# Three stage beginnings of an eight-stage kernel reordered: the 16-head loads, the quantized stage, the latents' queries

### What is the reference?

```python
x = x + L1_xattn(layernorm(x), ctx, ctx, mask, Wq, bq, Wk, bk, Wv, bv, Wo, bo)   # 16 heads of 8, masked
...
x = x + L2_xattn(layernorm(x), ctx, w_q, w_k, w_v, w_o)                          # 16 heads of 8, no mask, no bias
x = x + L2_ffn(layernorm(x), w1, b1, w2, b2)                                     # quantized
x = x + L3_xattn(ctx, layernorm(x), mask, ...)                                   # x are the latents

def L2_ffn(x, w1, b1, w2, b2):          # fix(t) = round(t * 256) / 256
    h = fix(x @ w1 + b1)                # 128 -> 512
    y = interp(h, 33 points on [-4, 4], exact GELU at the points)
    h = fix(where(h > 4, h, where(h < -4, 0, y)))
    return fix(h @ w2 + b2)             # 512 -> 128
def L3_xattn(...):                      # 8 heads of 64
    q = l2norm(layer_norm(latents) @ Wq) * q_scale
    k = l2norm(layer_norm(concat(x, latents)) @ Wk) * k_scale
    ...
```

### What was edited?

1. In a 16-head stage the norm of x now runs inside the stage's function. Weights, mask and contexts 0 and 1 are loaded, and constants set on GpSimd, in the norm's own block. Projection, splitting and storing of the queries go into the long block, in four chunks. The first chunk is stored ahead of the others. The work buffers of the queries and masks share memory with buffers of the loop.
2. The quantized stage loads its weights in the norm's block, keeps two copies of each work buffer, and runs chunk c+1's first part beside chunk c's second part. GpSimd's two steps go to VectorE, two of VectorE's to ScalarE.
3. In the latents' queries, pair g is scaled before the sums of squares of pair g+1 are taken. Context 1 is normalized after the first batch's squares and no longer ahead of the first batch.

```diff
-def attention_16_heads(nc, s, a, layer, masked, biased):
+def attention_16_heads(nc, s, a, layer, masked, biased, norm):
...
+        def load_first(sp):
+            sp.dma_start(wq[:, :], a[f"{layer}_WqT"]).then_inc(weights_loaded, 16)
...
+            for b in range(2):
+                sp.dma_start(ctx_T[b][:, :, :], a["ctx_T"][b].rearrange("d (t p) -> d t p", t=KT))\
+                    .then_inc(ctx_loaded[b], 16)
...
+        def set_first(pool):
+            nc.gpsimd.memset(wo_quad[:, :, :], 0.0).then_inc(zeroed, 1)
...
+            nc.gpsimd.memset(keys[0][KQ:KS, :, :].bitcast(F32), 1.0).then_inc(ones_set, 1)
+            for n in range(NQ):
+                nc.gpsimd.memset(queries[n][KQ:KS, :, :].bitcast(F32), 1.0).then_inc(ones_set, 1)
...
+            nc.gpsimd.memset(keys[1][KQ:KS, :, :].bitcast(F32), 1.0).then_inc(ones_set, 1)
+
+        norm(on_sync=load_first, on_pool=set_first, squares=heads_out[:, 3, :])
...
         @block.sync
...
+            store_terms(0, 1)
             if masked:
+                sp.wait_ge(masks_stored, 48)
+                sp.wait_ge(q_product, NCH)
                 load_valid(0)
-            load_context(0)
+            sp.wait_ge(terms_stored, 48)
             load_terms(0)
             load_terms(1)
-            load_context(1)
+            store_terms(1, NCH - 1)
             move_keys(0)
...
         @block.gpsimd
-            for n in range(NKB):
-                nc.gpsimd.memset(keys[n][KQ:KS, :, :].bitcast(F32), 1.0).then_inc(ones_set, 1)
...
             for b in range(B):
                 for n in range(2):
                     take_keys_lo(b, n)
                 spread_queries(b)
+                if b == 0:
+                    nc.gpsimd.memset(keys[2][KQ:KS, :, :].bitcast(F32), 1.0).then_inc(ones_set, 1)
+                    pool.wait_ge(ones_set, NQ + 5)
...
-def quantized(nc, s, a):
+def quantized(nc, s, a, norm):
...
+            pe.wait_ge(weights, 64)
+            hidden(0)
+            for c in range(NCH):
+                if c + 1 < NCH:
+                    hidden(c + 1)
+                output(c)
...
+            scale(0)
+            beyond(0)
+            for c in range(NCH):
+                if c + 1 < NCH:
+                    scale(c + 1)
+                cell_ends(c)
+                if c + 1 < NCH:
+                    beyond(c + 1)
...
-        @block.gpsimd
-        def _(pool):
-            with pool.Fori(0, NCH) as c:
-                pool.wait_ge(ends, c * 2 + 2)
-                nc.gpsimd.tensor_tensor(y1[:, :, :], y1[:, :, :], y0[:, :, :], ALU.subtract).then_inc(sloped, 1)
-                pool.wait_ge(sloped, c * 2 + 1)
-                pool.wait_ge(step, 1 + c * STEPS + 5)
-                nc.gpsimd.tensor_tensor(y1[:, :, :], y1[:, :, :], clamped[:, :, :], ALU.mult).then_inc(sloped, 1)
...
+            find_cells(0)
+            find_rests(0)
+            for c in range(NCH):
+                if c + 1 < NCH:
+                    find_cells(c + 1)
+                join(c)
+                if c + 1 < NCH:
+                    find_rests(c + 1)
+                add_output(c)
...
@@ the latents' queries, ScalarE and VectorE
-                    for g in range(PAIRS):
-                        if g + 1 < PAIRS:
-                            square(g + 1)
+                    square(1)
+                    root(0)
+                    root(1)
+                    nc.scalar.activation(lat_hi[:, :], latents[:, :], ACT.Copy).then_inc(rounded, 1)
+                    for g in range(2, PAIRS):
+                        take(g - 2)
+                        square(g)
                         root(g)
...
                     reduce(0)
+                    reduce(1)
                     for g in range(PAIRS):
-                        if g + 1 < PAIRS:
-                            reduce(g + 1)
+                        if g >= 2:
+                            reduce(g)
                         scale(g)
...
             normalize(0)
-            normalize(1)
             take_context(0)
...
-                if b >= 0 and b + 2 < B:
+                if b + 2 < B:
                     normalize(b + 2)
```

More of the change, by code:

```diff
@@ L919, in attention_16_heads @@
         acc, inv = sb("acc", [D, 4 * SQ]), sb("inv", [D, 4 * SQ])
+        q, q_hi, q_lo = heads_out[:, 0, :], heads_out[:, 1, :].bitcast(F32R), heads_out[:, 2, :].bitcast(F32R)
+        if masked:
+            mask_i, valid_all = k_full[0:B, :].bitcast(I32), heads_out[0:B, 3, 0:SK]
+            neg_all = [k_hi[0:B, :], k_lo[0:B, :]]
         ones_set, products, scratch_dve, scratch_act = (
@@ L929, in attention_16_heads @@
             sem(n) for n in ("probs_made", "probs_used", "acc_taken", "normed"))
+        weights_loaded, mask_loaded, quads_loaded, zeroed, cut, prep, q_product, q_made, q_split = (
+            sem(n) for n in ("weights_loaded", "mask_loaded", "quads_loaded", "zeroed", "cut", "prep", "q_product",
+                             "q_made", "q_split"))
+        q_hi_made = sem("q_hi_made")
+        terms_stored, masks_made, masks_stored = (sem(n) for n in ("terms_stored", "masks_made", "masks_stored"))
@@ new lines, in attention_16_heads @@
+        N_COLUMNS, N_QUADS = 3 if biased else 0, 8 if biased else 4
+        ALL_WEIGHTS = 16 * (3 + N_COLUMNS)
+        def load_first(sp):
+            sp.dma_start(wq[:, :], a[f"{layer}_WqT"]).then_inc(weights_loaded, 16)
+            sp.dma_start(wk[:, :], a[f"{layer}_WkT"]).then_inc(weights_loaded, 16)
+            sp.dma_start(wv[:, :], a[f"{layer}_WvT"]).then_inc(weights_loaded, 16)
+            if masked:
+                sp.dma_start(mask_i, a["mask_T"]).then_inc(mask_loaded, 16)
+            for b in range(2):
+                sp.dma_start(ctx_T[b][:, :, :], a["ctx_T"][b].rearrange("d (t p) -> d t p", t=KT))\
+                    .then_inc(ctx_loaded[b], 16)
+            sp.wait_ge(zeroed, 6)
+            if biased:
+                for column, name in ((bias, "bo"), (bias_q, "bq"), (bias_k, "bk")):
+                    sp.dma_start(column[:, :], a[f"{layer}_{name}"]).then_inc(weights_loaded, 16)
+            for j in range(4):
+                sp.dma_start(wo_quad[32 * j:32 * j + DK, :, :], a[f"{layer}_WoT"][j]).then_inc(quads_loaded, 16)
+                if biased:
+                    sp.dma_start(bv_quad[32 * j:32 * j + DK, :], a[f"{layer}_bv"][j]).then_inc(quads_loaded, 16)
@@ new lines, in set_first @@
+        def set_first(pool):
+            nc.gpsimd.memset(wo_quad[:, :, :], 0.0).then_inc(zeroed, 1)
+            nc.gpsimd.memset(bv_quad[:, :], 0.0).then_inc(zeroed, 1)
+            nc.gpsimd.memset(bias[:, :], 0.0).then_inc(zeroed, 1)
+            nc.gpsimd.memset(bias_q[:, :], 0.0).then_inc(zeroed, 1)
+            nc.gpsimd.memset(bias_k[:, :], 0.0).then_inc(zeroed, 1)
+            nc.gpsimd.memset(head_mask[:, :], 1.0).then_inc(zeroed, 1)
+            pool.wait_ge(zeroed, 6)
+            nc.gpsimd.affine_select(out=head_mask[:, :], in_=head_mask[:, :], compare_op=ALU.is_ge, fill=0.0,
+                                    base=0, pattern=[[-DK, H16]], channel_multiplier=1).then_inc(cut, 1)
+            pool.wait_ge(cut, 1)
+            nc.gpsimd.affine_select(out=head_mask[:, :], in_=head_mask[:, :], compare_op=ALU.is_ge, fill=0.0,
+                                    base=DK - 1, pattern=[[DK, H16]], channel_multiplier=-1).then_inc(cut, 1)
+            pool.wait_ge(cut, 2)
+            nc.gpsimd.memset(keys[0][KQ:KS, :, :].bitcast(F32), 1.0).then_inc(ones_set, 1)
+            for n in range(NQ):
+                nc.gpsimd.memset(queries[n][KQ:KS, :, :].bitcast(F32), 1.0).then_inc(ones_set, 1)
+            pool.wait_ge(ones_set, 1 + NQ)
+            for u in range(2):
+                nc.gpsimd.memset(v[u][:, :, :, DK:DK + 1], 1.0).then_inc(ones_set, 1)
+            pool.wait_ge(ones_set, 1 + NQ + 2)
+            nc.gpsimd.memset(keys[1][KQ:KS, :, :].bitcast(F32), 1.0).then_inc(ones_set, 1)
@@ L980, in move_maxima, with store_terms @@
                         .then_inc(row_moved, 16)
-            if masked:
+            def store_terms(first, chunks):
+                sp.wait_ge(q_split, first + chunks)
+                cols = slice(first * CH, (first + chunks) * CH)
+                for k, part in enumerate((q_hi, q_hi, q_lo)):
+                    sp.dma_start(q_dram[k, :, cols], part[:, cols].bitcast(F32)).then_inc(terms_stored, 16)
+            if masked:
+                sp.wait_ge(masks_made, 3)
+                sp.dma_start(valid_dram, valid_all).then_inc(masks_stored, 16)
+                for k in range(2):
+                    sp.dma_start(neg_dram[:, k, :], neg_all[k].bitcast(F32)).then_inc(masks_stored, 16)
+            store_terms(0, 1)
+            if masked:
+                sp.wait_ge(masks_stored, 48)
+                sp.wait_ge(q_product, NCH)
                 load_valid(0)
-            load_context(0)
+            sp.wait_ge(terms_stored, 48)
             load_terms(0)
             load_terms(1)
-            load_context(1)
```

(156 more changed lines are left out.)

60 lines of the change are left out of this document (22 added, 38 removed).

### Where does the old version spend its time?

The page is one execution under the profiler, slowest core; times in us unless marked ns, Lnnn a source line. Parts: engine busy times, 40 slices in busy tenths (PEclk is TensorE's granted clock), DMA queues, the critical chain, the costliest instruction groups (busy, mean ns, idle before and its releaser), DMA issues. The chain is left out here.

```text
span 4210.2 us, 97402 instructions
## 1 busy us (share of the span) xinstructions
PE 3663.7 (87%) x40674; PEld 2540.2 (60%) x40674; DVE 2620.1 (62%) x3681; ACT 2056.9 (49%) x3835; POOL 1103.8 (26%) x1043
## 2 busy tenths in 40 slices
PE   7789869999999799699999998256999999999988
PEld 4454437777777544377777776134666666666654
DVE  5634347777777233377777774446777887887751
ACT  3300026666666200156556664225777777777733
POOL 0000032222221100222222221213555555555530
PEclk8889879999999799799999999668999999999988
DMA  7810066655664100355555551010000000000000
GB/s 225 255 41 0 4 182 163 162 154 154 160 160 127 42 0 0 85 135 123 124 129 131 132 130 24 5 21 22 23 23 15 23 23 23 23 23 17 21 1 24
DMA packets 107986, 329.20 MB, mean 78 GB/s; under 512 B 54152, under 2 KB 55248, under 8 KB 107024
## 3 DMA queue, kind: packets, MB, share of 16 engines
q1 hardware_dynamic: 107567, 323.20, 29.0%
HBM read 168.20 MB, written 7.00 MB: 42 GB/s over the span
## 5 line engine op out<-in xcount | busy, mean ns | idle before, releaser
L1817 POOL TENSOR_TENSOR l_S<-l_S,l_shift 125x448 f32<-125x448 f32 (+1 forms) x416 | 461.1, 1148 | 329.2 <-ACT l_shift L2049 326.7
L1198 ACT ACTIVATE L1a_probs<-ps 125x448 f32<-125x448 f32 x768 | 383.7, 544 | 202.1 <-PE ps L1108 188.6
L1198 ACT ACTIVATE L2a_probs<-ps 125x448 f32<-125x448 f32 x768 | 383.1, 544 | 201.7 <-PE ps L1108 188.3
L1231 DVE TENSOR_REDUCE L2a_chunk_max<-ps 112x1 f32<-112x1000 f32 x256 | 300.8, 1196 | 142.5 <-PE ps L1071 142.1
L1231 DVE TENSOR_REDUCE L1a_chunk_max<-ps 112x1 f32<-112x1000 f32 x256 | 300.9, 1196 | 134.0 <-PE ps L1071 133.3
L1927 PE MATMUL ps<-l_S,l_z 125*128 125x448 f32 x768 | 342.9, 543 | 0.0
L2030 ACT ACTIVATE ctx_stats<-ps 125x512 f32<-125x512 f32 (+1 forms) x416 | 248.3, 597 | 180.6 <-PE ps L1875 171.5
L2095 DVE TENSOR_REDUCE l_norms<-ctx_stats 125x8 f32<-125x512 f32 (+1 forms) x416 | 268.2, 675 | 78.3 <-ACT ctx_stats L2030 78.2
L1071 PE MATMUL ps<-L1a_keys,L1a_queries 98*112 98x500 f32 x768 | 265.4, 428 | 49.9 <-DVE L1a_chunk_max L1231 20.5
L1071 PE MATMUL ps<-L2a_keys,L2a_queries 96*112 96x500 f32 x768 | 264.7, 427 | 48.2 <-DVE L2a_chunk_max L1231 20.7
L2121 DVE SCALAR_TENSOR_TENSOR l_S<-ps,l_neg_cols,l_inv_norms 125x448 f32<-125x448 f32 x384 | 256.2, 680 | 80.1 <-PE ps L1896 75.6
(11 more groups left out here) (399 smaller groups left out, 7581.9 us busy)
## 6 DMA issues: line engine op xcount, KB each, us to landing
L1a_keys<-L1a_k_hi SPq DMA_DIRECT2D x256, 187.5 KB
L2a_keys<-L2a_k_hi SPq DMA_DIRECT2D x256, 187.5 KB, 3.6
a_ctx_T<-in_ctx_T SPq DMA_DIRECT2D x32, 750.0 KB, 10.8
xn<-L_valid SPq DMA_DIRECT2D x32, 750.0 KB, 7.7
L1a_ctx_T<-in_ctx_T SPq DMA_DIRECT2D x32, 750.0 KB, 6.2
L1a_keys<-L1a_k_lo SPq DMA_DIRECT2D x128, 187.5 KB
L2a_ctx_T<-in_ctx_T SPq DMA_DIRECT2D x32, 750.0 KB, 6.4
L2a_keys<-L2a_k_lo SPq DMA_DIRECT2D x128, 187.5 KB, 4.1
```

The costliest lines, as they stand in the source:

```text
L1198: nc.scalar.activation(probs[t % NPR][:, h * HQ // 2:(h + 1) * HQ // 2], s.ps[0:KP, i % 3, 0:HQ // 2], ACT.Exp).then_inc(probs_made, 1)
L1231: ins = nc.vector.tensor_reduce(chunk_max[:, n, 0:1], product, AX.XY, ALU.max)
L1817: nc.gpsimd.tensor_tensor(S[b % 2][0:r, t, :], S[b % 2][0:r, t, :], shift[0:r, :], ALU.add)\
```

### What were the times without the change?

| | us |
|---|---|
| median of 3 executions (range) | 4218.62 (4218.07 to 4225.55) |
| the profiled execution: its own time / its span | 4211.92 / 4210.2 |
| TensorE busy | 3663.7 (87%) |
| VectorE busy | 2620.1 (62%) |
| ScalarE busy | 2056.9 (49%) |
| GpSimd busy | 1103.8 (26%) |

### What was predicted before the run?

TensorE's 87% lies in long loops left unchanged; waiting in four serial stretches between them should come off nearly one for one. Savings 24 + 22 + 47 + 11 + 9 = 113 us give 4105 us, 4088 to 4124 in 8 of 10.

### Did it help?

The kernel now needs 2.8% less time.

The changed kernel takes 4100.58 us (median of 4 executions, 4099.76 to 4106.73) beside 4219.01 us before: 118 us less, a ratio of 0.9719 with a 95% interval of 0.9702 to 0.9736. The profiled executions, one of each, are 112 us apart (span 4098.0 against 4210.2 us).

The account below looks back on a forecast made before the run.

Parts of the forecast that it names:

- 16-head stages, 24 and 22 us: Layers 1 and 2, first load to first row product: loads, constants, two block boundaries under the norm save 24 and 22 us.
- Quantized stage, 47 us: Quantized stage: VectorE bounds overlapped chunks, four take about 88 us instead of 132; weights' load under the norm; saves 47 us.
- Latents' queries, 11 us: Latents' queries: two pairs in flight shrink the step from some 8.5 to about 6 us, saving 11 us.
- Context 1's normalization, taken from the front of the first batch, 9 us: Latents' front: moving this normalization removes its 5.7 us wait and most of its 4.7 us, saving 9 us.
- The sum, 113 us: Whole kernel: savings of 24, 22, 47, 11 and 9 us add to 113 us, giving 4105 us.
- The way to end slower: 16-head loops, roughly 1,600 us: lower granted clock losing 8% gives back 128 us, ending at 4233 us; slower 0.02.

### Why was the prediction right, and where its terms were off?

It said 4105 us, 4088 to 4124; the kernel took 4100.6 us. **The main cause of the outcome is waiting removed from four serial stretches between the long loops, and it came off the end nearly one for one:** the stretches lost 123 us, the whole 118 (112 in the two profiled executions). Between the last write of x and the first row product the 16-head stages went from 78.8 to 52.8 and from 68.5 to 44.5 us, the quantized stage from 137.7 to 92.5, the latents' queries with the first context from 68.9 to 41.0. With each part alone on the kernel before, the whole took 44.7, 44.5 and 25.0 us less, 114 us together.

- *16-head stages, 24 and 22 us.* The step was that loads, constants and two block boundaries go under the norm ahead of the stage, and that about 39 and 30 us stay on the way to the first row product. Measured: 26.0 and 24.0 us gained, 37.7 and 29.0 left. The hiding under the norm is most of it: with the loads and constants put back behind the norm, in a block of their own, the stages took 14.4 and 18.0 us more, since GpSimd's 15 us of constants held that block open. The kernel before had them in other places, and its waits for them add up to 32 us as well. The other 18 us, from the query path merged into the long block, were not taken apart.
- *Quantized stage, 47 us.* Measured 45.2. The forecast's own figures, 132 to 88 us for the four chunks and 5 for the weights' load, make 49 and not 47; measured were 92.5 us after the norm, the load's 5 gone. The step was that VectorE bounds a chunk of the pipelined stage, with 16.5 us of work and 2 to 3 us of waiting for the second product. The work (16.4 us) and that wait (1.8 to 3.2) came as forecast. Not in the sum were 2.9 us of waiting for ScalarE, which make a chunk 21.2 to 22.5 us and not some 19; by the rows they come from the order on TensorE. Run one chunk after the other, without GpSimd, the stage took 111.8 us. So the overlap is worth 19 us and the weights' load 5; the other 21 go to GpSimd's absence, the steps moved to ScalarE, fewer table loads and an earlier scaling together.
- *Latents' queries, 11 us.* This is the term that was mis-sized: 18.8. The step said that with two pairs of token tiles in flight a pair shrinks from 8.5 to about 6 us. That is near TensorE's product and transpose at the lower of its two clock levels (3.62 and 1.94 us, 1.2 GHz), and the step had no change of clock in it. With shorter waits between its bursts TensorE went to the upper level, 2.4 GHz: product and transpose 1.88 and 1.09 us, the granted clock of the stretch 0.84 instead of 0.71, the last pairs 3.4 to 3.8 us. With this part alone on the kernel before the products were as short, so the new order itself raised the clock. Four extra products in TensorE's idle time, in the old order, raised it too (0.90), and brought a pair to 6.8 us and the stretch from 53.6 to 49.7: the clock alone gives 4 to 7 of the 18.8 us there, and the order is needed for the rest. The Trainium skill, "TensorE: Matmul & The Clock Gate", Part 1, says that the gate passes pulses by how busy the array has recently been; these rows agree (0.71 with the long waits, 0.84 with the shorter ones, 0.90 with the extra products).
- *Context 1's normalization, taken from the front of the first batch, 9 us.* Measured 9.1.
- *The sum, 113 us.* The terms came to 123 us in the traces. 11 us of longer unchanged stretches brought the profiled difference to 112. They are of the size of the scatter: the stretch ahead of every change took 493.2 to 500.2 us in eight traces. The closeness of the sum is in part this luck.
- *The way to end slower*, a lower granted clock in the 16-head loops, did not come: the granted clock was 0.98 in both loops before and after, and the median batch stayed at 25.3 us.

### What carries over to other kernels?

Look between the loops. A stage's beginning that loads, sets constants, computes and stores in separate blocks pays every block's longest engine (15 us of GpSimd constants held one open here); what does not need the last result can go under the norm ahead of it, as long as the slowest engine there ends with it. When two pipelines are interleaved, follow the order of each engine to its next wait: by the rows, the order on TensorE left 2.9 us a chunk here, which no run tried to win. And where TensorE idles between short bursts, a reordering that shortens the idle time may also raise its clock; take product lengths at both levels from rows and give the sum both.

### What was not expected of the hardware?

In the latents' queries one small VectorE step took 3.7 us; its six other runs took 0.16 to 0.18 us. VectorE and GpSimd, changed kernel:

```profile
2719.14 3.98 POOL L1671 TENSOR_TENSOR l_lat_lo<-l_latents,l_lat_hi 128x1792 fp32r<-128x1792 f32 x1 [7.71 <-ACT l_lat_hi L1749]
...
2719.43 3.71 DVE L1768 TENSOR_SCALAR l_q_inv<-l_q_inv 128x16 f32<-128x16 f32 x1
```

GpSimd began its subtraction 0.3 us earlier and ended at 2723.12; VectorE's step on 16 columns ended at 2723.14. The kernel with the latents' part alone shows the same (3.71 us beside 3.97). Before, the two did not meet: GpSimd's step ran while VectorE, but for one copy of 0.15 us, waited for ScalarE. So by these rows the new order pays about 3.5 us on VectorE for one meeting, an estimate, since no run here took the meeting away. The Trainium skill, "SBUF — State Buffer", section "Who interferes with whom", says that a VectorE instruction in a two-port mode and GpSimd lock a shared port pair for a whole instruction, and that whoever issues first blocks the other; the order and the length of these rows agree, but that VectorE's step was in such a mode no row shows.
